# A four-block decoder on Trainium2: the first block's gated network in three float32r products each

**Profiler page.** How to read it: one execution, slowest core, us unless ns; L and a number is a source line. 1 busy time by engine, 2 the same in 40 slices (tenths; PEclk the granted TensorE clock), 3 DMA queues, 4 the chain that set the end, 5 groups by cost and what they waited for, 6 DMA issues and landing times.

```text
span 1675.3 us, 22713 instructions
## 1 busy us (share of the span) xinstructions
PE 1572.6 (94%) x7657; PEld 825.4 (49%) x7659; DVE 1064.8 (64%) x2180; ACT 902.6 (54%) x1744; POOL 450.6 (27%) x553
## 2 busy tenths in 40 slices
PE   8999998998998999999988999999898999999998
PEld 3344445447885344444334555555343444555546
DVE  7622135686546699999747888888357626565516
ACT  5331315343435577777656777887334745555613
POOL 0000100103000355555304565665020102333300
PEclk9999999999999999999998999999998999999999
DMA  6000100110010000000055311110146110000000
GB/s 242 1 0 0 45 1 1 38 50 26 1 51 19 11 10 20 11 11 26 24 187 182 105 48 29 30 43 24 56 116 190 43 80 25 12 23 12 1 1 25
DMA packets 37704, 76.22 MB, mean 45 GB/s; under 512 B 4507, under 2 KB 23451, under 8 KB 36155
## 3 DMA queue, kind: packets, MB, share of 16 engines
q1 hardware_dynamic: 37590, 74.78, 14.0%
HBM read 57.89 MB, written 16.78 MB: 45 GB/s over the span
## 4 chain that ended last, share of the span: by engine, by line
PE 72%; DVE 12%; issue 7%; ACT 6%; POOL 1%; PEldq 1%; DMA 1%; SPq 1%; PEld 0%; DVEq 0%; POOLq 0%; ACTq 0%
PE ps L2397 6%; PE ps L356 4%; PE ps L1979 3%; PE ps L3316 3%; PE ps L1955 3%; PE ps L2386 3%; PE ps L2001 3%; PE ps L3281 3%; PE ps L3291 3%; PE ps L3336 2%; PE ps L230 2%; PE ps L2408 2%; PE ps L1965 2%; PE ps L3309 2%; PE ps L419 2%
## 5 line engine op out<-in xcount | busy, mean ns | idle before, releaser
L2652 POOL TENSOR_TENSOR work<-work,arena_b 128x512 f32<-128x512 f32 x128 | 168.2, 1317 | 117.1 <-ACT work L2516 117.1
L2606 DVE CUSTOM_DVE_ANT_0 work<-ps,arena_a 128x1024 f32<-128x1024 f32 x128 | 154.7, 1210 | 0.5 <-PE ps L2397 0.5
L2498 ACT ACTIVATE work<-work,small 128x1024 f32<-128x1024 f32 x128 | 146.7, 1146 | 4.5 <-DVE small L2606 4.4
L2397 PE MATMUL ps<-identity,work 128*128 128x128 f32 x1024 | 140.2, 279 | 6.2 <-DVE work L2618 1.8
L2397 PEld LDWEIGHTS ps<-identity,work 128*128 128x128 f32 x1024 | 116.4, 143 | 54.5 <-issue 28.8
L3498 POOL TENSOR_SCALAR ctx_keys<-ctx_keys,small 128x128 f32<-128x128 f32 (+3 forms) x128 | 66.9, 535 | 171.6 <-DVE small L3423 171.6
L2618 DVE TENSOR_TENSOR work<-ps,arena_b 128x512 f32<-128x512 f32 x128 | 87.9, 687 | 33.5 <-PE ps L2397 31.4
L2516 ACT ACTIVATE work<-ps 128x512 f32<-128x512 f32 x128 | 76.2, 596 | 58.9 <-PE ps L2397 56.1
L2171 POOL TENSOR_SCALAR work<-work 128x1024 f32<-128x1024 int32 x64 | 66.6, 1040 | 100.7 <-DVE work L2126 100.3
L2386 PE MATMUL ps<-work 96*128 96x512 bf16 x256 | 79.9, 395 | 13.8 <-DVE small L2606 8.4
L356 PE MATMUL ps<-work,arena_a 128*128 128x512 f32 x192 | 84.6, 593 | 1.9 <-DVE work L253 1.4
(11 more groups left out here) (425 smaller groups left out, 3377.3 us busy)
## 6 DMA issues: line engine op xcount, KB each, us to landing
work<-parts_k_L_xattn SPq DMA_DIRECT2D x14, 384.0 KB, 4.0
arena_a<-in_mask SPq DMA_DIRECT2D x2, 2048.0 KB, 8.3
arena_b<-in_groupT SPq DMA_DIRECT2D x2, 2048.0 KB, 9.0
head_weights<-in_w_L_xattn SPq DMA_DIRECT2D x8, 449.0 KB, 3.1
arena_a<-in_w_l_attn SPq DMA_DIRECT2D x1, 3072.0 KB, 16.4
head_weights<-in_w_L_attn SPq DMA_DIRECT2D x8, 384.0 KB, 3.1
work<-parts_q_L_attn SPq DMA_DIRECT2D x8, 384.0 KB, 4.5
work<-parts_k_L_attn SPq DMA_DIRECT2D x8, 384.0 KB, 5.3
```

The lines of the kernel that those rows point to most:

```text
L2397: mm = pe.transpose(t_psum[z][:, kt * P:(kt + 1) * P], prob[i % NP][:, o:o + P], k.iden[:, :])
L2498: act.activation(p, p, ACT.Exp, scale=-1.0, bias=minmax[:, i % 8:i % 8 + 1], accum_out=sums[:, i % 8:i % 8 + 1]).then_inc(*exped.up())
L2606: dve.tensor_tensor_reduce(prob[i % NP], s_psum[i % NS], NEG[:, b, qt, :], -1.0, BIG * 3e8, OP.add, OP.min, minmax[:, i % 8:i % 8 + 1]).th ...
L2652: pool.tensor_tensor(p, p, GT[:, b, 4:8, qt * P:(qt + 1) * P], OP.mult).then_inc(*weighed_pool.up())
```

**Old kernel.**

| | before |
|---|---|
| median of 3 runs | 1680.88 us (1678.1 to 1681.43) |
| the profiled execution's own time | 1676.67 us |
| its span | 1675.3 us |
| PE busy | 1572.6 us, 94% |
| DVE busy | 1064.8 us, 64% |
| ACT busy | 902.6 us, 54% |
| POOL busy | 450.6 us, 27% |
| chain that ended last, share of PE | 72% |
| granted TensorE clock, mean | 0.988 of full speed |

**Computes.**

```python
attn_out = _ln(out @ o_w.T, onorm_w, onorm_b)
x = x + gamma1 * attn_out
h2 = _ln(x, ln2_w, ln2_b)
mlp = jax.nn.silu(h2 @ gate_w.T) * (h2 @ up_w.T) @ down_w.T      # 256 -> 1024 -> 256
return x + gamma2 * mlp
```

**Change tried.** Weights and activations of the gated network are split into a high part, rounded to float32r, and a rest, the float32 value less the high part. Each float32 product becomes three float32r products into the same bank: high weights by high activations, low by high, high by low. ScalarE makes the high parts of the three weight matrices (`mlp_split`), six halves of 1024 columns, among its work for the attention. GpSimd makes the rests in place in `arena_a`: gate and up in four pieces of 512 columns each, down in four pieces, each behind a wait on a signal of VectorE. VectorE splits h2 (`h2_enter`, `h2_finish`) and each hidden tile (a cast and a subtraction after the product). The high parts lie in `arena_b`, for which the padded input of the convolution moves; the Silu buffers, the hidden tiles and their parts take new places, and both halves now share one set of hidden tiles. For the first tile, the products with the low part of h2 come after the second half's attention output. The down products wait for their hidden tiles one by one. Some of the woven layernorm steps come one tile later.

```diff
@@ -313,9 +313,8 @@
 def l0_attn(k):
     a, A, Bt, w = k.a, k.WA, k.WB, k.work
     W = {n: view(A, i * 512, 2, 256) for i, n in enumerate(("qk", "v", "g", "o"))}
-    Wg, Wu, Wd = view(A, 2048, 2, FF), view(A, 4096, 2, FF), view(A, 6144, FC, D)
     cosT, blk = view(Bt, 0, 2, S), view(Bt, 1024, P)
-    hpad = view(Bt, 2048, 2, B, S + 3)
+    hpad = view(Bt, 1152, 2, B, S + 3)
     wg, bg = view(k.small, 0, 2), view(k.small, 2, 2)
     E = 7 * K + S
     at = lambda b, o, *dims: view(w, b * E + o, *dims)
@@ -324,8 +323,17 @@
     dec, rdec = view(w, 15 * K, 2, S), view(w, 16 * K, 2, S)
     ones, gam = view(w, 17 * K, S), view(w, 17 * K + S, S)
     kr, out, ao, norm, h2 = kk, v, xc, r3, xc
-    hid = [at(b, K, FC, S) for b in range(B)]
-    sil = [[at(b, 6 * K + j * S, S) for j in range(2)] for b in range(B)]
+    W_high = [k.rounded(f"mlp_{n}_high", "arena_b", o, 2 * FF) for n, o in (("gate", 4096), ("up", 6144), ("down", 2048))]
+    W_low = [k.rounded(f"mlp_{n}_low", "arena_a", o, 2 * FF) for n, o in (("gate", 2048), ("up", 4096), ("down", 6144))]
+    W_raw = [A[:, o:o + 2 * FF] for o in (2048, 4096, 6144)]
+    h2_high = [view(k.rounded(f"h2_{n}_high", over, o, DC * S), 0, DC, S)
+               for n, (over, o) in enumerate((("arena_b", K), ("work", E + K)))]
+    h2_low = [view(k.rounded(f"h2_{n}_low", "work", n * E, DC * S), 0, DC, S) for n in range(B)]
+    hid_high = view(k.rounded("hidden_high", "work", K, FC * S), 0, FC, S)
+    low_a, low_b = k.rounded("hidden_low_a", "work", 5 * K, 5 * S), k.rounded("hidden_low_b", "work", 15 * K, 3 * S)
+    hid_low = [view(low_a, j * S, S) for j in range(5)] + [view(low_b, j * S, S) for j in range(3)]
+    hid = [view(w, 16 * K + S + j * S, S) for j in range(2)]
+    sil = [view(Bt, j * S, S) for j in range(2)]
     Hn = k.halves(k.Hn)
 
     ln1, nxt = k.ln, k.next
@@ -341,7 +349,9 @@
     k_out, k_sq, v_out, inverse, n_log, n_inv, g_out, o_out, silu, twice, widened = k.signals("act", 11)
     ratio, spread = k.signals("dve", 2)
     tap, decay, floored, khat, state, kr_done, decayed, memory, x2_done, hidden, resid = k.signals("dve", 11)
-    padded, scalars, shifted, x_early = k.signals("pool", 4)
+    padded, scalars, shifted, x_early, mlp_low = k.signals("pool", 5)
+    (mlp_high,) = k.signals("act", 1)
+    h2_top, h2_rest, hid_top, hid_rest = k.signals("dve", 4)
     GATE, UP = (2, 3), (4, 5)
 
     def sync(sp):
@@ -391,33 +401,48 @@
         ln3.var(pe, 0, beats=4)
         ln4.mean(pe, 0, x2_done(1), beats=14)
         ln4.var(pe, 0, beats=6)
-        pe.wait_ge(*mlp_in(1))
         for n in range(B):
             if n == 0:
                 k.beat(k.bank(1), 12)
                 pe.wait_ge(*v_out(2))
-            pe.wait_ge(*ln4.out(n + 1))
+            else:
+                pe.wait_ge(*h2_rest(2 * n + 2))
             for m in range(FC):
                 i = n * FC + m
                 if i >= 2:
                     pe.wait_ge(*silu(i - 1))
-                project(pe, GATE[i % 2], Wg, h2[n], m).then_inc(*gated.up())
+                if n == 0 and m % 2 == 0:
+                    pe.wait_ge(*mlp_low(m + 2))
+                widen_high(pe, GATE[i % 2], 0, n, m)
+                if i:
+                    widen_low(pe, GATE[i % 2], 0, n, m).then_inc(*gated.up())
                 if i >= 2:
                     pe.wait_ge(*hidden(i - 1))
-                project(pe, UP[i % 2], Wu, h2[n], m).then_inc(*upped.up())
+                widen_high(pe, UP[i % 2], 1, n, m)
+                if i:
+                    widen_low(pe, UP[i % 2], 1, n, m).then_inc(*upped.up())
                 if n == 0:
                     second_half(pe, m)
-                if n and nxt and m == 2:
+                if i == 0:
+                    pe.wait_ge(*h2_rest(2))
+                    widen_low(pe, GATE[0], 0, n, m).then_inc(*gated.up())
+                    widen_low(pe, UP[0], 1, n, m).then_inc(*upped.up())
+                if n and nxt and m == 3:
                     nxt.mean(pe, 0, resid(1))
-                if n and nxt and m == 4:
+                if n and nxt and m == 6:
                     nxt.var(pe, 0)
-            pe.wait_ge(*hidden(FC * n + FC))
             if n:
                 pe.wait_ge(*resid(1))
             for m in range(DC):
                 for kt in range(FC):
-                    mm = pe.matmul(k.bank(m), Wd[:, kt, m * P:(m + 1) * P], hid[n][:, kt, :], start=kt == 0,
-                                   stop=kt == FC - 1)
+                    if m == 0:
+                        pe.wait_ge(*hid_rest(FC * n + kt + 1))
+                        if n == 0 and kt % 2 == 0:
+                            pe.wait_ge(*mlp_low(FC + kt // 2 + 1))
+                    o = kt * D + m * P
+                    pe.matmul(k.bank(m), W_high[2][:, o:o + P], hid_high[:, kt, :], start=kt == 0, stop=False)
+                    pe.matmul(k.bank(m), W_low[2][:, o:o + P], hid_high[:, kt, :], start=False, stop=False)
+                    mm = pe.matmul(k.bank(m), W_high[2][:, o:o + P], hid_low[kt], start=False, stop=kt == FC - 1)
                 mm.then_inc(*downed.up())
         if nxt:
             nxt.mean(pe, 1, resid(2))
@@ -425,6 +450,20 @@
     def enter(pe, what, bank, b):
         for m in range(DC):
             mm = project(pe, bank + m, W[what], xc[b], m)
+        return mm
+
+    def widen_high(pe, bank, which, n, m):
+        for c in range(DC):
+            o = c * FF + m * P
+            if n == 0 and m == 0:
+                pe.wait_ge(*h2_top(c + 1))
+            pe.matmul(k.bank(bank), W_high[which][:, o:o + P], h2_high[n][:, c, :], start=c == 0, stop=False)
+            pe.matmul(k.bank(bank), W_low[which][:, o:o + P], h2_high[n][:, c, :], start=False, stop=False)
+
+    def widen_low(pe, bank, which, n, m):
+        for c in range(DC):
+            o = c * FF + m * P
+            mm = pe.matmul(k.bank(bank), W_high[which][:, o:o + P], h2_low[n][:, c, :], start=False, stop=c == DC - 1)
         return mm
 
     def magnitudes(pe, b):
@@ -448,7 +487,7 @@
             ln3.var(pe, 1)
         if m == 4:
             ln4.mean(pe, 1, x2_done(2))
-        if m == 5:
+        if m == 6:
             ln4.var(pe, 1)
 
     def scalar(act):
@@ -466,15 +505,22 @@
         root_again(act, 1)
         widen(act, 1)
         keys(act, 0)
+        act.wait_ge(*mlp_in(1))
+        mlp_split(act, 0, 0)
+        mlp_split(act, 0, 1)
         unit(act, 0)
         values(act, 0, 6)
         act.preload_act_table(ACT.Sigmoid)
         gates(act, 0)
+        mlp_split(act, 1, 0)
         keys(act, 1)
         gates(act, 1)
         act.preload_act_table_set(LN_EXP)
+        mlp_split(act, 1, 1)
         unit(act, 1)
         attended(act, 0)
+        mlp_split(act, 2, 0)
+        mlp_split(act, 2, 1)
         ln3.square(act, 0)
         values(act, 1, 2)
         ln3.root(act, 0)
@@ -487,14 +533,18 @@
                 if n == 0:
                     second_half_scalar(act, m)
                 act.wait_ge(*gated(i + 1))
-                if m >= 2:
+                if i >= 2:
                     act.wait_ge(*hidden(i - 1))
-                act.activation(sil[n][m % 2], k.bank(GATE[i % 2]), ACT.Silu).then_inc(*silu.up())
-                if n and nxt and m == 3:
+                act.activation(sil[m % 2], k.bank(GATE[i % 2]), ACT.Silu).then_inc(*silu.up())
+                if n and nxt and m == 4:
                     nxt.square(act, 0)
         if nxt:
             act.preload_act_table_set(LN_EXP)
             nxt.root(act, 0)
+
+    def mlp_split(act, which, j):
+        o = slice(j * FF, (j + 1) * FF)
+        act.activation(W_high[which][:, o], W_raw[which][:, o], ACT.Copy).then_inc(*mlp_high.up())
 
     def root_again(act, b):
 
@@ -540,9 +590,9 @@
             attended(act, 1)
         if m == 2:
             ln3.square(act, 1)
-        if m == 5:
+        if m == 6:
             ln4.square(act, 1)
-        if m in (3, 6):
+        if m in (3, 7):
             act.preload_act_table_set(LN_EXP)
             (ln3 if m == 3 else ln4).root(act, 1)
             act.preload_act_table(ACT.Silu)
@@ -595,8 +645,10 @@
         second(dve, 0)
         ln4.centre(dve, 0)
         remember(dve, 1)
-        ln4.scale(dve, 0)
+        h2_enter(dve, 0)
         recall(dve, 1)
+        h2_finish(dve, 0)
+        dve.wait_ge(*x_early(1))
         for n in range(B):
             for m in range(FC):
                 i = n * FC + m
@@ -604,12 +656,39 @@
                     second_half_vector(dve, m)
                 dve.wait_ge(*silu(i + 1))
                 dve.wait_ge(*upped(i + 1))
-                dve.tensor_tensor(hid[n][:, m, :], k.bank(UP[i % 2]), sil[n][m % 2], OP.mult).then_inc(*hidden.up())
+                dve.tensor_tensor(hid[m % 2], k.bank(UP[i % 2]), sil[m % 2], OP.mult).then_inc(*hidden.up())
+                if i == FC:
+                    dve.wait_ge(*downed(DC))
+                dve.wait_ge(*hidden(i + 1))
```

(57 more changed lines are left out.)

**Predicted.** The prediction took TensorE's matmuls to set the pace in the first block's gated network. Its terms, -18.3 - 1.4 + 1 + 2 = -16.7 us, gave 1664 us, with a range of 1657 to 1672.

**After the run.** New time over old: 0.990, so faster.

The changed kernel takes 1661.83 us (median of 4 runs, 1661.06 to 1663.02), the kernel before in the same session 1679.7 us (1678.1 to 1681.43). The ratio is 0.990, with a 95% interval of 0.988 to 0.992: 17.9 us less. A repeat gave 1661.68 us and a ratio of 0.9911 (0.9895 to 0.9927).

A forecast was written before the change was run, and what follows sets the result against it.

The forecast's parts named there:

- The products: Gated network, first block: 96 float32 products at 0.875 us become 288 float32r products at 0.228 us, a gain of 18.3 us.
- Waiting tile by tile before the down products: VectorE's last product, 0.69 us, no longer stands alone before each of the two down parts: -1.4 us.
- The start: First gate product about 1.2 us sooner, but later rests of h2 and attention waiting for the recall: net +1 us.
- The stalls of the second half's layernorms: Second half's layernorms: their chain and table loads meet shorter matmul stretches, adding 2 us of stalls.
- VectorE's 1.81 us per tile against TensorE's 2.74: Per network tile, VectorE's work with added cast and subtraction, 1.81 us, stays below TensorE's twelve products, 2.74 us.
- The strongest way to a slower kernel: Splits delay work before 73 us; VectorE and GpSimd stretch 16 tiles from 3.5 to over 4 us: 1688 us; slower 0.04.

**Why the prediction was right.**

The prediction said 1664 us from 1680.88, a change of -16.7; the kernel measured 1661.83 us, 17.9 below the kernel beside it, and its gated network takes 84.17 us instead of 101.27, 17.1 less. The main cause is the one it named: TensorE paces the network, and three float32r products of 512 columns take less of it than one float32 product. Counted from the chains of waits, 96 float32 products took 82.5 us (0.859 each), 288 float32r products take 67.2 us (0.233 each), so 15.3 of the 17.1 us are the products'; TensorE's busy time within the network fell by 15.4 us. With the down products alone put back to float32, the network took 4.0 us longer; with the 96 products of low weights taken out, it took 17.3 us less, although VectorE, ScalarE and GpSimd still did their splits.

Term by term:

- **The products were forecast at -18.3 us and measured -15.3.** Two prices were off, by 1.5 us each. The float32 product was read from rows of matmuls that start after a pause of TensorE, 14.00 us for 16, 0.875 each; rows without a pause in front take 13.73 us, 0.859 each. The float32r product was taken from the last block at 0.228 us and measured 0.233. Placing the products with the same weights side by side did not change that.
- **Waiting tile by tile before the down products was forecast at -1.4 us.** Given to the float32 kernel alone, these waits took 2.2 us off the network: two pauses of 0.84 us, and 0.27 us that each row of down products took longer after its pause.
- **The start was forecast at +1 us and came out near -0.3.** The forecast had the first gate product 1.2 us sooner, and it is: 1.45 us after the last root (ScalarE's last step of the first half's layernorm before the network) instead of 2.62. What was priced too high is the waiting after it. From the last root to the end of the second half's attention output TensorE now goes 2.3 us without work of the network or of that attention output; before, it was 2.6 us, and the forecast amounts to 3.6. The early start itself is worth more than those 1.2 us: with TensorE made to wait for both parts of h2, the network took 6.2 us longer. TensorE was then idle from 73.4 to 78.1 us, its granted clock fell to 0.50, and the next products took 0.43 us each. The sum has no term for the clock and needed none: TensorE's longest pause within the changed kernel's network is 0.8 us, and the granted clock stays at 1.00.
- **The stalls of the second half's layernorms were forecast at +2 us.** TensorE waits 0.8 us at 88 us, and the cause is not the one given. The table loads fit: behind its start TensorE waits nowhere else in the network. It is a cast on VectorE that takes 1.39 us instead of 0.43, since a GpSimd instruction is running. Without GpSimd's work on the weights the network took 0.95 us less, and 0.93 us less with that work kept but its last gate and up instructions placed behind two different tiles instead of one and the ones after them a tile later.
- **VectorE's 1.81 us per tile against TensorE's 2.74** (2.80 at 0.233 us a product) had the order right: with every hidden subtraction done twice, 11 us more work on VectorE, the network took only 2.9 us longer, half of it from a fallen clock.
- **The strongest way to a slower kernel**, VectorE and GpSimd stretching each other, names a real mechanism that this change avoids almost everywhere. Without the waits that place GpSimd's work on the weights, VectorE's operations with two SBUF inputs took 2.2 to 2.3 us instead of 1.2, GpSimd's 2.3 instead of 1.27, and the kernel 1667.6 us instead of 1661.7, a third of the gain; about 3 us of the loss in the trace were the clock's, after TensorE had been left idle. It was forecast to reach the sixteen tiles; it struck ahead of them, and in front of the first gate product. The price given, 1688 us, is not worked out: sixteen half microseconds on 1680.9 give 1689, and what the down products would still save, 6 us at the forecast's prices, is left out.

So the total was nearly right in part by luck, because errors cancelled: the products brought 3.0 us less than forecast, and the waits, the start and the layernorms together cost 3.2 us less. The four measured terms, -15.3, -2.2, -0.3 and +0.95, add up to -16.9 us; 0.2 of the 17.1 us are not accounted for.

**What to carry to other kernels.**

Where TensorE paces a stretch of float32 products of 512 columns, three float32r products in place of one bring 0.859 - 3 x 0.233 = 0.16 us for each, a fifth; the splits are free only where the other engines have idle time, so count their work per tile against the new, shorter tile. GpSimd's share of the splitting belongs beside VectorE's waits and its operations on PSUM, in pieces short enough to end before VectorE's next operation on SBUF alone. And when a new operand arrives late, give TensorE the part of the product that does not need it: an idle TensorE loses the wait and can lose half of its clock after it. Take the price of a product from a row of matmuls that has no pause in front.

**What the runs showed of the hardware that was not expected.**

- VectorE and GpSimd take turns: three casts that take 0.43 us alone met a GpSimd instruction and ended 0.28 or 0.29 us after it. With GpSimd's work on the weights back to back, VectorE's two-input operations of 1.22 us took 2.17 to 2.32 us and GpSimd's of 1.27 took 2.24 to 2.31, so each waited about as long as an instruction of the other takes. VectorE's subtractions that read PSUM kept their 1.27 us for two. The Trainium skill, GPSIMD Engine Reference, section 1 (Specifications), tells of the shared interfaces and the two SBUF inputs, and these rows agree.
- With TensorE idle for 4.7 us the granted clock fell to 0.50, and it cost 2.4 us on top of the wait: eight products at 0.43 instead of 0.23 us, and 4.19 instead of 3.43 us for the attention output. Shorter pauses can do it too, but need not: with every hidden subtraction done twice the clock fell to 0.50 after a pause of 2.0 us, and in the kernel without the low-weight products a pause of 2.4 us left it at 1.00.
- A row of matmuls that starts after a pause takes about 0.26 us longer at the same granted clock of 1.00: 14.00 instead of 13.73 us for 16 float32 products, 10.54 instead of 10.30 for 12, and 1.98 instead of 1.72 for the two of a layernorm's variance.
- A float32r product of 512 columns took 0.233 us in this network and 0.2275 us in the last block, both at a granted clock of 1.00. The order of the weights does not explain it.
